# A block of two modulated attentions: waits that stood alone before an increment now stand at the instructions that they guard

**Profiler page.** One profiled execution on the slowest core, in us unless ns is written; L12 is line 12 of the kernel. 1 busy time (PEld: TensorE's weight loads), 2 busy tenths in 40 slices (PEclk: granted clock), 3 DMA queues, 4 the chain that ended last, 5 costly groups with the idle time before them and its releaser, 6 DMA issues.

```text
span 2094.6 us, 30463 instructions
## 1 busy us (share of the span) xinstructions
PE 1808.6 (86%) x10752; PEld 1042.7 (50%) x10752; DVE 1512.6 (72%) x2733; ACT 1083.8 (52%) x1998; POOL 993.1 (47%) x654
## 2 busy tenths in 40 slices
PE   4788878999888876999988878699998887779997
PEld 3566443444366543444446654344436664434443
DVE  5688577777578677777758858777757885777774
ACT  0566232666567522466647743256665762326664
POOL 0332245666633235466753322666673322456665
PEclk8899888999999997999999999799999998879999
DMA  3000034001100004201020002500111000440011
GB/s 120 1 1 1 1 128 121 16 8 39 55 27 1 1 33 155 62 16 46 1 81 1 2 1 82 163 12 16 39 42 41 1 1 1 134 115 15 10 39 41
DMA packets 55711, 87.48 MB, mean 42 GB/s; under 512 B 13188, under 2 KB 32004, under 8 KB 52868
## 3 DMA queue, kind: packets, MB, share of 16 engines
q1 hardware_dynamic: 55560, 85.54, 14.2%
HBM read 49.68 MB, written 35.70 MB: 41 GB/s over the span
## 4 chain that ended last, share of the span: by engine, by line
PE 61%; DVE 21%; ACT 8%; issue 5%; DMA 2%; SPq 2%; POOL 1%; POOLq 0%; ACTq 0%; DVEq 0%
PE PS L1129 11%; PE PS L1254 11%; PE PS L1242 9%; PE PS L1267 5%; PE PS L1063 5%; PE PS L1031 4%; DVE MXP L817 4%; PE PS L1055 3%; DVE XSQ L776 3%; ACT XSQ L571 3%; PE PS L1035 3%; PE PS L1172 2%; PE PS L1199 2%; DVE QKT L756 2%; DVE QKS L867 2%
## 5 line engine op out<-in xcount | busy, mean ns | idle before, releaser
L817 DVE TENSOR_REDUCE MXP<-PS 128x1 f32<-128x512 f32 x960 | 598.3, 681 | 204.3 <-PE PS L1129 200.8
L476 POOL TENSOR_TENSOR TS<-PR 128x1024 f32<-128x1024 f32 (+1 forms) x256 | 573.4, 2240 | 337.3 <-ACT PR L642 333.7
L642 ACT ACTIVATE PR<-PS 128x512 f32<-128x512 f32 x960 | 504.9, 602 | 427.9 <-PE PS L1242 424.6
L1129 PE MATMUL PS<-KOP,QOP 96*128 96x512 f32 x960 | 423.4, 461 | 46.2 <-DMA KOP<-k_scr 35.5
L1242 PE MATMUL PS<-QOP,KOP 97*128 97x512 f32 x960 | 379.7, 409 | 18.6 <-ACT PR L642 12.6
L1129 PEld LDWEIGHTS PS<-KOP,QOP 96*128 96x128 f32 x960 | 191.1, 200 | 301.5 <-DVE MXP L817 175.7
L1254 PE MATMUL PS<-PR,V 128*32 128x512 f32 x1920 | 273.8, 606 | 0.0
L1063 PE MATMUL PS<-PB,QKT 128*128 128x512 f32 x768 | 221.4, 424 | 27.6 <-DVE QKT L756 27.6
L1242 PEld LDWEIGHTS PS<-QOP,KOP 97*128 97x128 f32 x960 | 181.6, 192 | 86.1 <-ACT PR L642 50.2
L433 POOL TENSOR_SCALAR PK<-XSK 128x1024 f32<-128x1024 f32 x64 | 67.2, 1051 | 283.4 <-DVE VE L741 212.3
L1063 PEld LDWEIGHTS PS<-PB,QKT 128*128 128x128 f32 x768 | 141.1, 191 | 71.0 <-DVE QKT L756 44.4
(11 more groups left out here) (143 smaller groups left out, 2583.3 us busy)
## 6 DMA issues: line engine op xcount, KB each, us to landing
KOP<-k_scr SPq DMA_DIRECT2D x84, 256.0 KB, 6.2
k_scr<-QKS SPq DMA_DIRECT2D x64, 256.0 KB, 2.8
QOP<-q_scr SPq DMA_DIRECT2D x180, 64.0 KB, 2.0
q_scr<-QKS SPq DMA_DIRECT2D x40, 256.0 KB, 2.9
X<-in_L_attn_x_dram SPq DMA_DIRECT2D x16, 512.0 KB, 4.7
out_dram<-X SPq DMA_DIRECT2D x16, 512.0 KB, 3.1
QOP<-MXT SPq DMA_DIRECT2D x240, 0.5 KB
KOP<-k_scr SPq DMA_DIRECT2D x48, 64.0 KB, 2.0
```

The lines of the kernel that those rows point to most:

```text
L476: g.tensor_tensor(sums(k)[:, 0:len(stage)], pair[:, :, 0], pair[:, :, 1], ALU.add).then_inc(S["psum_t"], 1)
L642: a.activation(PR[:, k % 2, w, q], bank(score_bank(p, n, w, q)), ACT.Exp).then_inc(S["ex"], 1)
L817: v.tensor_reduce(MXP[:, u % 2, i, kc:kc + 1], bank(max_bank(p)), AX.X, ALU.max).then_inc(S["am_rd"], 1)
L1129: mm(bank(max_bank(p)), QOP[0:96, u % QS6, i * P:(i + 1) * P], KOP[0:96, h % KS6, kc * CH:(kc + 1) * CH], start=True, stop=True).then_inc( ...
```

**Timings so far.**

- median of 3 runs: 2090.26 us (2088.7 to 2100.32)
- profiled execution, its own time: 2096.37 us
- span of the profiled execution: 2094.6 us
- instructions: 30463
- PE busy: 1808.6 us (86%)
- DVE busy: 1512.6 us (72%)
- ACT busy: 1083.8 us (52%)
- POOL busy: 993.1 us (47%)
- chain that ended last: PE 61%, DVE 21%, ACT 8%, issue 5%, DMA 2%, SPq 2%

**Reference program.**

```python
def favorplus_features(x, proj):
    xw = jnp.einsum('bhtd,hmd->bhtm', x, proj)
    xw = xw - jnp.max(xw, axis=-1, keepdims=True)
    x_norm_sq = jnp.sum(x * x, axis=-1, keepdims=True)
    return jnp.exp(xw) * jnp.exp(-0.5 * x_norm_sq) + EPS

def attn(x, Wq, Wk, Wv, Wo, bo, proj):            # 16 heads of 16, 64 features
    Q, K, V = heads(Wq) / math.sqrt(dk), heads(Wk) / math.sqrt(dk), heads(Wv)
    phiQ = favorplus_features(Q, proj) * inv_sqrt_m
    phiK = favorplus_features(K, proj) * inv_sqrt_m
    KV = jnp.einsum('bhtm,bhtd->bhmd', phiK, V)
    num = jnp.einsum('bhtm,bhmd->bhtd', phiQ, KV)
    den = jnp.einsum('bhtm,bhm->bht', phiQ, jnp.sum(phiK, axis=2))[..., None] + EPS
    return jnp.einsum('btd,ed->bte', merged(num / den), Wo) + bo

def ffn(x, ...):                                  # 4 experts, 8 heads of 32
    for e in range(4):
        xn = _layernorm(x[:, e * n:(e + 1) * n, :], norm_w, norm_b)
        m = d // 2 ** e                           # q, k, v from the first m columns
        ...
    attn = jax.nn.softmax(jnp.einsum('bhqd,bhkd->bhqk', q, k) * scale, axis=-1)
    attn_out = jnp.einsum('bhqk,bhkd->bhqd', attn, v)
    ...                                           # output projection m x m for each expert, plus x

x = L0_attn_x                                     # (4, 2048, 256) float32
mod = (_silu(L0_c) @ L0_wmod).reshape(L0_c.shape[0], 6, 1, -1)
sa, ca, ga, sb, cb, gb = (mod[:, 0], mod[:, 1], mod[:, 2], mod[:, 3], mod[:, 4], mod[:, 5])
ga = (2 * (ga >= 0) - 1) * jnp.maximum(jnp.abs(ga), 0.25)     # gb alike
x = x + ga * attn(_layernorm(x) * (1 + ca) + sa)
x = x + gb * ffn(_layernorm(x) * (1 + cb) + sb)
```

**Change tried.** Every wait of the form "wait, then increment `passed`" becomes a plain wait. Nothing reads `passed`, which goes. A plain wait that comes right before a data instruction stands at that instruction; of several in a row, one does. No data instruction, wait value or order of data instructions changes.

```diff
--- before.py
+++ after.py
@@ -24,16 +24,13 @@
 class Chain:
 
 
-    def __init__(self, eng, sem, passed=None):
-        self.passed = passed
+    def __init__(self, eng, sem):
         self.eng, self.sem, self.base, self.n, self.outer = eng, sem, 0, 0, []
 
     def __call__(self, ins):
         ins.then_inc(self.sem, 1)
         self.n += 1
         self.eng.wait_ge(self.sem, self.base + self.n)
-        if self.passed is not None:
-            self.eng.sem_inc(self.passed, 1)
 
     def enter(self, i, per):
         self.outer.append((self.base, self.n, per))
@@ -220,7 +217,7 @@
                    ve2 rstd2 ve3 rstd3 h2a h2m h2 x2 x2T xn_sb qp q_tmp q_hi q_lo scr0 scr1 scr2 vp v2_sb init_ok
                    q_in0 q_in1 q_in2 q_in3 q_in4 q_in5 kf0 kf1 kf2 kf3 k_in1 k_in2 k_in3 k_in4 k_in5 k_in6 k_in7
                    one_set one_st k_one am am_rd mxt shift0 shift1 shift2 shift3 shift4 shift5
-                   sc_b ex pv psum_t den2 cs_up c_out pool_own rcp at at_last base ops fin st0 st1 st2 st3 fin_n dve_own passed""".split()
+                   sc_b ex pv psum_t den2 cs_up c_out pool_own rcp at at_last base ops fin st0 st1 st2 st3 fin_n dve_own""".split()
         S = {n: sem(n) for n in names}
         q_in = [S[f"q_in{i}"] for i in range(QS6)]
         shift = [S[f"shift{i}"] for i in range(QS6)]
@@ -268,12 +265,10 @@
             for t in range(NT):
                 tile(t, t % 2, t)
 
-        def wait_apart(eng, *waits):
-
+        def wait_all(eng, *waits):
 
             for s_, value in waits:
                 eng.wait_ge(s_, value)
-                eng.sem_inc(S["passed"], 1)
 
 
         @block.sync
@@ -324,7 +319,7 @@
                                          QKS[:, n % 3, half].bitcast(F32)).then_inc(scr[n % 3], 16)
 
                     n0 = blocks(s)[0][0]
-                    wait_apart(sp, stored(b, n0), stored(b, n0 + 2))
+                    wait_all(sp, stored(b, n0), stored(b, n0 + 2))
                     for r, half in ((0, 0), (32, 0), (64, 1)):
                         sp.dma_start(KOP[r:r + DH, 0, e * CH:(e + 1) * CH].bitcast(F32),
                                      k_scr[half, 0:DH, e * CH:(e + 1) * CH]).then_inc(S[f"kf{e}"], 16)
@@ -343,7 +338,7 @@
                         dst = QOP[96:97, u % QS6, :].bitcast(F32).rearrange("o (t g n) -> o t g n", t=TPC, g=4)[:, :, g]
                         sp.dma_start(dst, MXT[32 * g:32 * g + TPC, u % 2, :]).then_inc(shift[u % QS6], 16)
 
-                wait_apart(sp, *[stored(b, n) for n in range(NQ - 3, NQ)])
+                wait_all(sp, *[stored(b, n) for n in range(NQ - 3, NQ)])
                 sp.dma_start(KOP[96:97].bitcast(F32).rearrange("o s t -> o (s t)"),
                              one_scr.rearrange("(o s) t -> o (s t)", o=1)).then_inc(S["k_one"], 16)
                 load_k(1)
@@ -355,7 +350,7 @@
                         if u < NU:
                             load_shift(u)
                     if p < len(stages) - 1:
-                        wait_apart(sp, (S["sc_b"], exps(b, p, STEPS - 1, len(stage) - 1, 1)))
+                        wait_all(sp, (S["sc_b"], exps(b, p, STEPS - 1, len(stage) - 1, 1)))
                     for u in range(first_of[p] + QS6, first_of[p] + len(stage) + QS6):
                         if u < NU:
                             load_q(b, u)
@@ -369,10 +364,10 @@
                     sp.dma_start(ov[:, bass.ds(b * NC + e, 1)].rearrange("p o t d -> p (o t) d"),
                                  X[:, slot(s)]).then_inc(st[s], 16)
                     if k > 0 and not last:
-                        wait_apart(sp, (st[slot_of[results[k - 1]]], 16 * (b + 1)))
+                        wait_all(sp, (st[slot_of[results[k - 1]]], 16 * (b + 1)))
                         load_x(b + 1, slot_of[results[k - 1]])
                 if not last:
-                    wait_apart(sp, (st[slot_of[results[-1]]], 16 * (b + 1)))
+                    wait_all(sp, (st[slot_of[results[-1]]], 16 * (b + 1)))
                     load_x(b + 1, slot_of[results[-1]])
 
             for b in range(B):
@@ -395,14 +390,14 @@
             pool.wait_ge(S["mh_ok"], 1)
             pool.wait_ge(S["setup_ok"], 1)
             def rsqrt_tile(b, t, par):
-                wait_apart(pool, (S["ve1"], b * NT + t + 1))
+                wait_all(pool, (S["ve1"], b * NT + t + 1))
                 g.tensor_tensor(RSTD1[:, par:par + 1], VE1[:, par:par + 1], minus_half[:, 0:1], ALU.pow
                                 ).then_inc(S["rstd1"], 1)
 
             def low_h(b, t):
 
                 n = b * NT + t
-                wait_apart(pool, (S["hT"], KD * (n + 1)), (S["hT_hi"], KD * (n + 1)))
+                wait_all(pool, (S["hT"], KD * (n + 1)), (S["hT_hi"], KD * (n + 1)))
                 g.tensor_tensor(HTR[:, 1], HT[:], HTR[:, 0].bitcast(F32), ALU.subtract).then_inc(S["hT_lo"], 1)
 
             def prelude(b):
@@ -421,20 +416,20 @@
             def batch(b):
                 def rsqrt(cols, ready, signal, n):
 
-                    wait_apart(pool, (S[ready], n))
+                    wait_all(pool, (S[ready], n))
                     g.tensor_tensor(RSTD[:, cols], VE[:, cols], minus_half[:, cols], ALU.pow).then_inc(S[signal], 1)
 
                 def tile(t, par, at):
                     n = b * NT + t
 
                     if at >= 2:
-                        wait_apart(pool, (S["kv"], n - 1))
-                    wait_apart(pool, (S["expk"], n + 1))
+                        wait_all(pool, (S["kv"], n - 1))
+                    wait_all(pool, (S["expk"], n + 1))
                     g.tensor_scalar(PK[:, par], XSK[:], FAVOR_EPS, PHI, ALU.add, ALU.mult).then_inc(S["phik"], 1)
                     if at < NT - 3:
                         rsqrt_tile(b, t + 3, 1 - par)
 
-                    wait_apart(pool, (S["xh"], n + 1), (S["gated"], 2 * (b + 1)))
+                    wait_all(pool, (S["xh"], n + 1), (S["gated"], 2 * (b + 1)))
                     src = X[:, bass.ds(t, 1)].rearrange("p t d -> p (t d)")
                     g.tensor_tensor(src, src, BOG[:], ALU.add).then_inc(S["xb"], 1)
                     if at < NT - 2:
@@ -445,7 +440,7 @@
                     if 1 <= it < NC:
                         s = it - 1
                         for op, m, ready, signal in ((ALU.mult, 2, "h2a", "h2m"), (ALU.add, 1, "h2m", "h2")):
-                            wait_apart(pool, (S[ready], (NC if ready == "h2a" else NC - 1) * b + s + 1))
+                            wait_all(pool, (S[ready], (NC if ready == "h2a" else NC - 1) * b + s + 1))
                             g.tensor_tensor(Hh[:, slot(s)], Hh[:, slot(s)],
                                             MODB[:, bass.ds(b, 1), m, :].broadcast_to([P, TPC, D]), op
                                             ).then_inc(S[signal], 1)
@@ -454,8 +449,8 @@
                     if it >= 1:
                         rsqrt(slot(it - 1), "ve3", "rstd3", NC * b + it)
 
-                wait_apart(pool, (S["x2"], NT * (b + 1)))
-                own_g = Chain(pool, S["pool_own"], S["passed"])
+                wait_all(pool, (S["x2"], NT * (b + 1)))
+                own_g = Chain(pool, S["pool_own"])
                 own_g.enter(b, PER_P)
                 gate = MODB[:, bass.ds(b, 1), 3, :]
                 own_g(g.tensor_tensor(OWG[:], OWT[:], gate.broadcast_to([P, KD, D]), ALU.mult))
@@ -478,7 +473,7 @@
                     for i, (z, at) in enumerate(RECIPROCALS):
                         if k == at + 1:
                             rows = min(width[z], P)
-                            wait_apart(pool, (S["rcp"], TPC * (len(RECIPROCALS) * b + i + 1)))
+                            wait_all(pool, (S["rcp"], TPC * (len(RECIPROCALS) * b + i + 1)))
                             g.tensor_tensor(NUM[0:rows, z], NUM[0:rows, z], SUM[0:rows, z], ALU.mult
                                             ).then_inc(S["at"], 1)
 
@@ -498,7 +493,7 @@
                 waits = [(S["xT"], n + 1)]
                 if at >= 1:
                     waits.append((S["qkv"], n))
-                wait_apart(act, *waits)
+                wait_all(act, *waits)
                 for k in range(KD):
                     a.activation(HT[:, k], bank(5)[:, D + k * P:D + (k + 1) * P], ACT.Identity,
                                  bias=MODC[:, 0, k, bass.ds(b, 1)], scale=MODC[:, 1, k, bass.ds(b, 1)]
@@ -535,7 +530,7 @@
                 a.activation(V1[:, par], bank(5)[:, 0:D], ACT.Copy).then_inc(S["v_sb"], 1)
 
             def query_features(b, t, half):
-                wait_apart(act, (S["eqt"], 2 * (b * NT + t) + half + 1))
+                wait_all(act, (S["eqt"], 2 * (b * NT + t) + half + 1))
                 a.activation(PHIQ[:, half * 4:half * 4 + 4, bass.ds(t * P, P)],
                              bank(6).rearrange("p (g n) -> p g n", g=4), ACT.Copy, bias=FAVOR_EPS * PHI,
                              scale=PHI).then_inc(S["phiq"], 1)
@@ -718,7 +713,7 @@
                 for t, src in zip(tiles, srcs):
```

(8 more changed lines are left out.)

**Estimate beforehand.** It took the tile loop as bound by a chain of waits through TensorE, ScalarE and VectorE, and the softmax attention by TensorE. Gains of 2.6 + 2.4 + 0.5 = 5.5 us off 2090.3 gave 2084.8 us, range 2075 to 2093.

**After the run.** The kernel needs nearly the same time, 0.46% less.

| | before | after |
|---|---|---|
| median | 2091.53 us | 2082.02 us |
| ratio, 95% interval | | 0.9954 (0.9941 to 0.9967) |
| span of the profiled execution | 2094.6 us | 2077.7 us |
| instructions | 30463 | 29744 |
| PE / DVE / ACT / POOL busy | 1808.6 / 1512.6 / 1083.8 / 993.1 us | 1807.0 / 1512.4 / 1084.5 / 996.5 us |

The changed kernel takes 0.9954 of the time before, 9.6 us less (6.9 to 12.3 by the interval). It is faster, and by its ratio less than 0.5%, which would be 10.5 us; the interval reaches over that bound. Each kernel ran 12 times; one run of the kernel before took 5873.09 us and does not enter the ratio. The busy times of the engines moved by under 2 us, except for GpSimd, whose spans are rough and which has 3.4 us more. What went is idle time between the operations.

A forecast was written before the change was run, and what follows sets the result against it.

The forecast's parts named there:

- the tile loop gains at the copy into PHIQ, and only there: Tile loop: one changed wait, at PHIQ, lies on the chain; the others are long met or their reader has slack.
- 0.04 us a tile, 2.6 us in all: Tile loop, copy into PHIQ: the gap shrinks from 0.10 to 0.06 us in each of 64 tiles.
- 2.4 us for the statistics: Behind the loop, VectorE: 0.10 us off each of 8 calls a batch, some 6 on the chain, over four batches.
- 0.5 us for the rest: Chained GpSimd operations and the hand-over between batches: may give about 0.5 us more.
- The way in which it would have become slower: Behind the loop, transfers and engine pairs reorder: 4.8 us more a batch, 19 us in all, 2104 us; slower by over 0.5%: 0.07.
- Nothing for the softmax attention: Softmax attention: bound by TensorE, with transfers and sums coming early, so no gain was given to it.
- Faster, within 0.5%: Whole kernel: 2084.8 us, faster but within 0.5%; chance of within 0.5%: 0.76, of faster by over 0.5%: 0.17.

**Why the forecast had the right direction and too small a gain.**

**The cause.** A wait in an instruction of its own, ahead of the data instruction that it guards, holds up that data instruction after the semaphore has come: the waiting instruction has to pass first, and the data instruction starts only then. With the wait at the data instruction, ScalarE starts its copy into PHIQ (the random features of the queries) 0.037 us after TensorE's end instead of 0.123 us, and VectorE starts bn_aggr 0.034 us after bn_stats instead of 0.145 us. The program lost 720 semaphore instructions, but in the tile loop the gain came only from the wait that ends last on the chain. The cause is shown by two kernels. With all increments kept but set ahead of waits at the data instructions, the program had 274 semaphore instructions more than before, and the ratio was 0.9955, that of the change (0.9954). With the increments removed and the waits left apart, it was 0.9983.

The Trainium skill, page "Advanced Engine Details and Errata", section "Sequencer Loop", says that an engine instruction is pushed into the engine's queue and waits for its semaphores there, while a control instruction is started in the sequencer's microcode. The traces agree as far as they reach: 0.04 us where the data instruction waits by itself, 0.10 us where a separate semaphore instruction waits ahead of it. Why the separate one costs 0.06 us more, no run here shows.

**That the tile loop gains at the copy into PHIQ, and only there: right.** With this site alone changed the inner tile went from 9.04 to 8.96 us, and with all others changed but not this one it stayed at 9.04 us. The rows that told it were the 0.50 us from PHIQ to QKT: QKT is on the chain and follows PHIQ at a fixed distance.

**0.04 us a tile, 2.6 us in all: too small, and this is the first term that was mis-sized.** A tile became 0.09 us shorter, 5.7 us over 64 tiles; the loops of the four batches took 4.9 us less in the two traces, and the kernel with only this site changed gained 4.4 us (2.5 to 6.1). The price was a difference of two gaps that were read from two different views: 0.10 us at PHIQ from the chain of waits, and 0.06 us at ScalarE's copy into DENS, where the wait stands at the copy, from the timeline. The two views end a matmul at different moments. In the kernel before, one and the same hand-over, to the copy into NUMS with its wait at the copy, is 0.02 us in the chain (224.49 to 224.51):

```profile
223.45 1.04 PE PS L1149 x8
224.49 0.02 issue
224.51 0.11 ACT NUMS L588
```

In the timeline it is 0.06 us (223.38 + 1.07 = 224.45, to 224.51):

```profile
223.38 1.07 PE L1149 MATMUL PS<-PHIQ,NW 128*32 128x512 f32 x8
...
224.51 0.60 ACT L588 ACTIVATE NUMS<-PS 128x512 f32<-128x512 f32 x1 [0.98 <-PE PS L1149]
```

The chain ends a matmul where its semaphore is set, the timeline at an end that is modelled. From the semaphore to the start, the traces have a median of 0.108 us at PHIQ before, 0.023 us at PHIQ after, and 0.023 us at DENS in both kernels: the difference is 0.085 us, nearly all of the 0.09 us that a tile gained. The modelled end lies 0.014 us ahead of the semaphore at PHIQ's plain transposes, and about 0.045 us at the packed matmuls of 32 columns ahead of DENS. So with the timeline alone the price would have been 0.06 us, and with the chain alone, 0.10 against 0.02 us, 0.08 us. A gap between two operations of VectorE, with no matmul in it, gives nearly the right size too: 0.13 us against 0.03 us.

**2.4 us for the statistics and 0.5 us for the rest: too small together, the second term.** With everything but the PHIQ site changed the kernel gained 5.9 us (3.8 to 8.0). The price at the statistics was right, 0.11 us measured for 0.10 forecast. Their number was not: the forecast had 6 of 8 calls a batch on the chain, and the chain has 18 of the 32 before and 16 after, some 4 a batch, so about 2 us. At the start of the four loops one more bn_aggr and the first norm, which waits for GpSimd's RSTD (0.151 us before, 0.036 us after), are on the chain as well, about 0.9 us in all. Other sites have the same price and are seldom on the chain: the hand-over from VectorE to GpSimd's modulation of Hh went from 0.18 to 0.08 us, and that from TensorE to ScalarE's HT, in the 7 or 8 places where ScalarE is idle, from 0.12 to 0.04 us. These waits on the chain make about 3 us of the 5.9; where the rest lies, the next two paragraphs say as far as the traces tell.

**The way in which it would have become slower** was another order of transfers and engines behind the loop, 4.8 us more in each batch. That stage became shorter. It begins at a clock that differs from batch to batch, so batches are compared by the granted clock of their first 10 us, over the six profiled kernels:

| waits of this stage | began at 0.50 to 0.57 | began at 0.83 |
|---|---|---|
| wait and increment apart (2 kernels) | 4 batches, 121.5 to 122.6 us, mean 122.2 | 4 batches, 118.6 to 119.7 us, mean 119.3 |
| wait apart, no increment (1 kernel) | 3 batches, 120.0 to 120.9 us, mean 120.5 | 1 batch, 119.1 us |
| wait at the reader (3 kernels) | 9 batches, 118.7 to 120.9 us, mean 119.8 | 3 batches, 118.1 to 118.8 us, mean 118.6 |

So the stage gained 2.3 us in a batch that begins at the low clock, and about 0.8 us in one that begins at 0.83. The second agrees with the waits on the chain, 4 or 5 times 0.11 us, as nearly as the scatter allows. The first is more than they add up to. Why is not shown.

**Nothing for the softmax attention: open.** From its first exponential to the start of its last it took 224.1, 224.9, 224.1 and 225.7 us before, and 224.4, 224.2, 223.8 and 224.7 us after. The four batches together took 898.8 us before and 899.1 us with only the PHIQ site changed, and 896.8 to 897.2 us in the four kernels in which the waits of this stage differ from before. That would be 2 us, but the batches of one kernel differ by as much, so it is not shown.

**The forecast held partly by luck.** It said 2085 us, and 2082.0 us were measured. The range of 2075 to 2093 us is 18 us wide and holds almost no gain at all as well as nearly three times the 5.5 us forecast, so that it held says little of the terms. The forecast gain of 5.5 us lies below the measured interval of 6.9 to 12.3 us, and the term for PHIQ and the one for all the rest both came out too small. "Faster, within 0.5%" came out by 9.6 us against a bound of 10.5 us.

**What to carry to other kernels.**

On a chain that goes from engine to engine, the wait for the semaphore that comes last should be a field of the instruction that needs it: each separate waiting instruction costs 0.06 to 0.07 us there, and an increment on it 0.03 to 0.04 us more. Of two waits in a row these builds leave the first one stated at the data instruction, so state the one that comes last first: GpSimd's copy into PK started 0.16 us after its last wait where that one was left apart, and 0.09 us where it stood at the copy. Count the chain's passages, not the instructions: of 1052 instructions that waited and incremented, 128 stood ahead of PHIQ, one a tile of them is on the chain, and they gave nearly half of the gain. To price such a gap, take both gaps from one view, and of the same pair of engines and the same kind of operation: two views can differ by 0.04 us in where a matmul ends, as much as was forecast for a tile.

**What the runs showed of the hardware.**

- An increment in an instruction of its own costs no time that shows when it stands ahead of a wait (ratio 0.9955, 0.9939 to 0.9972, with all of them kept), and 0.03 to 0.04 us when the wait is in the same instruction: the gap at bn_aggr is 0.145 us with it and 0.103 us without.
- A data instruction that holds its own wait starts 0.023 us after the semaphore is set, whether packed matmuls, plain transposes (ScalarE's copies into DENS and PHIQ) or VectorE's bn_stats (bn_aggr, 0.024 us) set it. With the wait in an instruction ahead of it, it is 0.083 us at PHIQ and 0.092 us at bn_aggr, and with the increment too 0.108 and 0.134 us.
- The same stage of the same kernel began at a granted clock of 0.50 in one batch, which is the level of 1.2 GHz, and at 0.83 in another, a mix of both levels. In the 10 us ahead of it TensorE had been at 1.00 in both. The stage then took 122.46 us and 118.56 us. With such a scatter inside one execution, a gain of 9.6 us can't be read from two profiles, and is read from the median of many runs.
